# Loading the shifted image stacks by channel group instead of by shift

**Profiler page.** How to read it: one execution, slowest core, us unless ns; L and a number is a source line. 1 busy time by engine, 2 the same in 40 slices (tenths; PEclk the granted TensorE clock), 3 DMA queues, 4 the chain that set the end, 5 groups by cost and what they waited for, 6 DMA issues and landing times.

```text
span 138.0 us, 2509 instructions
## 1 busy us (share of the span) xinstructions
PE 119.1 (86%) x832; PEld 78.8 (57%) x832; DVE 84.1 (61%) x282; ACT 65.7 (48%) x158; POOL 67.3 (49%) x137
## 2 busy tenths in 40 slices
PE   0599879458999999999999789799999899999960
PEld 0387645125646554667665578577777665665620
DVE  2886778411352877355374735586664787989990
ACT  4102214400775869759495871522222289833520
POOL 3477350820010699597578989858201043433220
PEclk9999999965589999999999999999999999999999
DMA  4992299999629849995000000000000024306895
GB/s 89 340 402 88 107 293 213 275 268 232 135 100 200 274 58 316 220 233 124 5 0 2 0 5 0 0 0 0 0 0 5 0 61 113 86 0 128 132 236 193
DMA packets 8508, 17.01 MB, mean 123 GB/s; under 512 B 1200, under 2 KB 2224, under 8 KB 8496
## 3 DMA queue, kind: packets, MB, share of 16 engines
q1 hardware_dynamic: 6768, 13.05, 36.8%
q10 hardware_dynamic: 1296, 2.92, 5.8%
q0 software_dynamic: 432, 0.88, 4.8%
HBM read 10.84 MB, written 6.01 MB: 122 GB/s over the span
## 4 chain that ended last, share of the span: by engine, by line
PE 50%; DVE 16%; DMA 11%; POOL 8%; issue 8%; ACT 4%; SPq 1%; ACTq 0%; DVEq 0%
PE bank L845 12%; PE bank L859 7%; PE bank L812 5%; PE bank L987 5%; DMA shared<-scratch 5%; DVE part L691 4%; PE bank L883 3%; PE bank L960 3%; PE bank L969 3%; DMA scratch<-X 3%; DMA fst<-first_in 2%; DVE T L628 2%; DVE X_means L542 2%; PE bank L963 2%; PE bank L789 2%
## 5 line engine op out<-in xcount | busy, mean ns | idle before, releaser
L845 PE MATMUL bank<-shared,dw_stack 96*32 96x288 f32 x384 | 28.5, 432 | 3.4 <-DMA shared<-scratch 3.4
L845 PEld LDWEIGHTS bank<-shared,dw_stack 96*32 96x32 f32 x384 | 11.2, 114 | 14.5 <-issue 3.9
L1113 ACT ACTIVATE hid<-bank,bn_bias,bn_inv 128x288 f32<-128x288 f32 x16 | 8.7, 587 | 17.6 <-PE bank L859 17.6
L789 PE MATMUL bank<-X,fst 128*128 128x192 f32 (+4 forms) x56 | 14.8, 355 | 0.0
L1089 ACT ACTIVATE X<-bank,x_bias 128x288 f32<-128x288 f32 x16 | 7.4, 497 | 15.3 <-DVE x_bias L438 14.0
L812 PE MATMUL bank<-X,l_b 128*128 128x288 f32 x32 | 12.8, 515 | 0.3 <-ACT X L1089 0.3
L859 PE MATMUL bank<-hid,pw_b 128*128 128x288 f32 x32 | 10.9, 468 | 1.6 <-DVE pw_b L535 1.1
L1284 POOL TENSOR_SCALAR Y<-X_means,x_r,x_nmr 128x576 f32<-128x576 f32 x8 | 11.1, 1392 | 0.8
L1101 ACT ACTIVATE hid<-bank,bn_bias,s 128x288 f32<-128x288 f32 x16 | 8.7, 580 | 3.9 <-PE bank L845 3.5
L1167 ACT ACTIVATE shared<-bank,bias 128x288 f32<-128x288 f32 (+1 forms) x16 | 8.0, 520 | 5.1 <-PE bank L987 4.7
L883 PE MATMUL bank<-y_t 128*128 128x128 f32 x72 | 10.1, 286 | 0.4 <-ACT y_t L1125 0.4
(11 more groups left out here) (196 smaller groups left out, 255.4 us busy)
## 6 DMA issues: line engine op xcount, KB each, us to landing
shared<-scratch SPq DMA_DIRECT2D x21, 312.0 KB, 6.6
scratch<-X ACTq DMA_DIRECT2D x8, 338.0 KB, 4.5
X<-x_in SPq DMA_DIRECT2D x8, 288.0 KB, 5.2
out<-X_means SPq DMA_DIRECT2D x4, 288.0 KB, 2.3
shared<-scratch SPq DMA_DIRECT2D x6, 156.0 KB, 4.3
out<-shared SPq DMA_DIRECT2D x12, 72.0 KB, 1.8
out<-X POOLq DMA_DIRECT2D x3, 288.0 KB, 4.5
lat<-late_in SPq DMA_DIRECT2D x1, 480.0 KB, 6.6
```

What stands on the lines that cost most here:

```text
L789: nc.tensor.matmul(bank[:, 0:cols], ident, X[:, 0, 0:cols], start=True, stop=True)
L845: ins = nc.tensor.matmul(ps_conv[h][g * CG:(g + 1) * CG, 0:HALF], dw_stack[:, g * KS + kw, :], window[:, h * HR:(h + 1) * HR, kw:kw + W], ...
L1113: nc.scalar.activation(half(hid2[:, b % 2, :], h), ps_turn[h][:, 0:HALF], ACT.Relu, bias=bn_bias[:, 1:2], scale=bn_inv[:, 1:2]).then_inc(h ...
```

**Starting point.**

- time, median of 3 runs (lowest to highest): 139.83 us (137.86 to 141.22)
- the profiled execution's own time: 140.21 us
- its span: 138.0 us
- TensorE matmul busy: 119.1 us, 86% of the span
- VectorE, ScalarE, GpSimd busy: 84.1, 65.7, 67.3 us
- DMA queue q1 (SyncE's), 13.05 MB in 6768 packets: 36.8% of 16 engines' span
- stack loads, 21 of 312 KB: 6.6 us from issue to landing (median)
- stack loads, 6 of 156 KB (image 0): 4.3 us
- TensorE idle before the depthwise matmuls, for stack loads: 3.4 us

**Computes.**

```python
x = x + _L0_conv_ref(_gn(x), ...)   # 1x1 convolution with routed weights
x = x + _L1_conv_ref(_gn(x), ...)   # depthwise 3x3, norm, relu, prune, 1x1, norm, relu, prune
x = x + _L2_conv_ref(_gn(x), ...)   # whitening over all images (10 Newton steps), rotation
x = x + _L3_conv_ref(_gn(x), ...)   # coordinate attention
...
h = lax.conv_general_dilated(x, dw_w, window_strides=(1, 1), padding=((1, 1), (1, 1)), feature_group_count=C_IN, ...)
```

**Patch.** Each image's stack is loaded by four DMAs, one for each channel group, each over all 96 partitions. The source is one access pattern of three dimensions: shift, channel, 624 elements. Image 0 is no longer loaded in two column halves, and the semaphore for its second half goes.

```diff
-        stacked = [sem(f"stacked{b}") for b in range(B + 1)]
+        stacked = [sem(f"stacked{b}") for b in range(B)]
...
-                parts = (slice(0, WIDE // 2), slice(WIDE // 2, WIDE)) if b == 0 else (slice(0, WIDE),)
-                for n, part in enumerate(parts):
-                    for k in range(KS):
-                        sp.dma_start(stack[k * CG:(k + 1) * CG, b % STACKS, :, part],
-                                     scratch[b, :, k * PW + part.start:k * PW + part.stop]
-                                     .rearrange("(g c) n -> c g n", g=CGS)).then_inc(stacked[B * n + b], 16)
+                for g in range(CGS):
+                    shifted = bass.AP(scratch.tensor, (b * C + g * CG) * PH * PW,
+                                      [[PW, KS], [PH * PW, CG], [1, WIDE]])
+                    sp.dma_start(stack[:, b % STACKS, g, :], shifted).then_inc(stacked[b], 16)
...
-                    pe.wait_ge(stacked[b], 16 * KS)
-                elif b == 0:
-                    pe.wait_ge(stacked[B], 16 * KS)
+                    pe.wait_ge(stacked[b], 16 * CGS)
```

**Effect.** The edit cost 41.8% of the run time.

The kernel after the change takes 197.48 us (median of 5 runs, 196.22 to 198.36), before 139.83 us (137.86 to 141.22). The ratio is 1.418, with a 95% interval of 1.404 to 1.432: 57.65 us more by the medians.

What follows compares the result with a forecast made beforehand. The prediction took the stack loads, on three DMA engines, as the bound, not TensorE: 16 us to the first stack read, 118 us for eight images at 14.8 us, 66 us after, together 200 us, range 178 to 240.

Steps and rivals of the forecast that it cites:

- likeliest case: Stack loads: division along the three shifts puts all work on three DMA engines; kernel 200 us, slower given 0.84.
- three engines carry all of the stack loads: Each stack load is divided along its outermost dimension, three shifts: 319 KB an image for each of three engines.
- The time of an image: Stack load of one image on three engines: 14.8 us at 21.6 GB/s each, 23.0 us at 13.9 GB/s.
- side case, an engine less disturbed: Stack loads: an engine less disturbed than among 16 would bring the kernel to about 180 us.
- What follows the start of the last image's depthwise matmuls: After the last stack load: the rest from image 7's first depthwise half to span end, 66 us as before.
- The sum: Whole kernel: first stack read ready at about 16 us, eight images 118 us, the rest 66 us, together 200 us.
- The side step: Image 0's loads in one piece: saved packets bring image 1 forward by 1 to 2 us.

**Why the prediction was right, and where a step of it missed.**

The main cause of the 57.65 us is that each stack load is divided along the outermost dimension of its source, three shifts, and so runs on three of the sixteen DMA engines. Four measurements show it: the DMA share stands at 0.19 while the loads run (3.0 engines, 76 GB/s, against 1.05 and 222 GB/s before); with the 32 channels put outermost, and the same bytes, partitions and number of loads, the kernel took 139.13 us beside 138.57 us for the kernel before; with a fourth shift loaded besides, four outermost in place of three, it took 197.45 us with a third more bytes, at a share of 0.26 and 102 GB/s; and each stack load brings 3 packets under 512 B with three shifts outermost, 4 with four and 16 with the channels. The prediction named this as its likeliest case, at 200 us. The Trainium skill, "DMA: Bandwidth & Descriptors", section "Why a DMA increments its semaphore by 16 and not by 1", states that the number of engines is the largest one up to 16 that divides the slowest dimension of both access patterns; the runs agree, with three engines for 3, four for 4 and sixteen for 32. That it is the lowest-numbered engines, as the page also says, no run here shows.

Step by step:

- That three engines carry all of the stack loads: right.
- The time of an image, 14.8 us from 21.6 GB/s for one engine: this term was mis-sized. The steps between images were 12.56 us, 25.4 GB/s. The 21.6 GB/s was a sixteenth of the 346 GB/s that all engines reached together, on the loads of the inputs; three engines that run without the other thirteen moved more, one by one. The prediction had this as its side case, an engine less disturbed, at about 180 us. Eight images took 109.8 us (16.2 to 125.97 us) in place of 118, where eight steps of 12.56 us would be 100.5. Nearly all of the 9.3 us between lies in two places, in each of which some 1.1 MB of padded images were being written too: image 0 took 18.3 us and the step from image 2 to 3 took 15.9 us. That the writes cause it was not tested by a run of its own; the prediction had no term for them.
- What follows the start of the last image's depthwise matmuls, taken over as 66 us: 68.7 us, at a mean clock of 0.95 in place of 1.00. The lower clock (mean granted 0.807 over the span, against 0.962 before) costs 19.5 us of TensorE's busy time in all, but nearly all of that is hidden, as every image's depthwise matmuls had to wait for their load anyhow (3.12 us still for the last). Only about 2.7 us of it can be on the path.
- The sum, 16.2 + 109.8 + 68.7 = 194.7 us of span. That the time came within 3 us of the forecast is in part luck. The rate alone, at its measured size, would have made 16.2 + 100.5 + 66 = 182.7 us; these two places (9.3 us), the longer rest (2.7 us) and the 2.2 us by which the time lies above the span (196.93 against 194.7 us in the profiled execution) brought it back near 200.
- The side step, that loading image 0 in one piece in place of two column halves would bring image 1 forward by 1 to 2 us: with that alone image 1's depthwise matmuls started at 31.49 us against 29.11 us, later and not earlier, mostly as its padded image was written 2.1 us later; the load itself took 7.46 us against 7.19 us. With the channels outermost they started at 29.55 us. The step missed; it weighs little, as the kernel with it alone took 141.59 us (137.52 to 142.34).

The layout has a gain, but a small one. With the channels outermost, SyncE's queue keeps the sixteen engines busy for 30.7% of 140.1 us, against 36.8% of 138.0 us before, for the same 13.05 MB, and TensorE's waits for the stack fall from 3.4 to 2.2 us. (That its loads land in 4.4 us against 6.6 us is in good part their size, 240 KB against 319 KB.) But image 1's stack came no earlier, behind it TensorE did not wait for a stack in either kernel, and the kernel is no faster.

**What to carry to other kernels.**

Read the first dimension of both access patterns of a DMA before anything else: a small one leaves most of the engines without work, however many partitions the load has, and the page of the profile shows it as a flat DMA share, here 0.19 for three engines and 0.26 for four, with long issues on the engine that issues the loads. What the better order asks for can be paid elsewhere, here by numbering the partitions channel * 3 + shift and laying out the weights to match. A sixteenth of the full rate was too low for an engine that works with few others; and a faster load gives no more than its waits, here 3.4 us of 138.

**What was not expected of the hardware.**

One packet's time on a DMA engine was not the same in all kernels. SyncE's queue, packets, MB and share of sixteen engines: first the kernel before from 56 to 63 us, then the kernel after from 84 to 110 us, then the kernel with the channels outermost from 56 to 63 us.

```profile
q1 hardware_dynamic: 693, 1.54, 103.4%
```

```profile
q1 hardware_dynamic: 822, 1.98, 19.4%
```

```profile
q1 hardware_dynamic: 563, 1.19, 59.4%
```

Share x 16 engines x stretch / packets gives 167 ns, 98 ns and 118 ns, for packets of 2,222, 2,409 and 2,114 bytes on average. Loads of 32 partitions, spread over all sixteen engines, were the slowest for each packet; loads of 96 partitions on sixteen engines came nearer to what three engines alone had (123 ns from 56 to 60 us, where their share was 0.91). The Trainium skill, "SBUF — State Buffer", section "Door 1: The DMA port swizzle", says that 32 partitions reach 8 of 16 ports, with an asymptote of about 218 GB/s. The 222 GB/s of the kernel before, from 56 to 63 us, is close to it, 2% above. The kernel with the channels outermost moved 259 GB/s from 56 to 60 us and, with writes of padded images among them, 301 GB/s from 22 to 30 us (264 GB/s before), both at a share of 0.93; that lies above it, as loads on more ports should. The cause itself was not isolated by a run of its own.

An issue on SyncE took up to 6.7 us (7.2 us with four shifts) when about five loads, 32 packets on each engine they use, were already waiting. Both kernels with few engines had the same five loads outstanding when the last issue ended, though one load was 240 KB and the other 319 KB.
